# Storing routed results from four buffers behind the w3 loads, logits in portions, values turned two steps later

### Which function is being tuned?

```python
x = x + attn(layernorm(x), weight_qkv, weight_proj)      # 16 heads of 128, 4 key/value groups, causal
x = x + xattn(layernorm(x), ctx, ctx)                    # 32 heads of 16, 8 key/value heads
x = x + ffn(layernorm(x))

def ffn(x):                                              # C = 512, I = 352, E = 8, K = 2
    probs = softmax(xf @ gate_w.T)                       # the logits
    topk_p, topk_i = top_k(probs, K)
    comb = (one_hot(topk_i, E) * topk_p[..., None]).sum(axis=1)
    h = silu(einsum('nc,eic->eni', xf, w1)) * einsum('nc,eic->eni', xf, w2)
    y = einsum('enc,ne->nc', einsum('eni,eci->enc', h, w3), comb)
    return y + silu(xf @ sw1.T) * (xf @ sw2.T) @ sw3.T
```

### What was edited?

Results of routed tiles are kept in four places of `y_s` instead of two, and a slot's results are stored one slot later instead of two, behind the load of the third weight instead of ahead of it. Of the logits, four tiles are made ahead of the steps and three in each of steps 0 to 3; the first tile of the shared expert is turned right after the first logits tile. The picks move to step 4, and the places to step 6. In self-attention `vt` moves from step 9 to step 11. The diff, cut:

```diff
-    plan = {6: ["k"], 7: ["v"], 8: ["q0"], 9: ["vt"], 10: ["q1"], 12: ["q2"], 14: ["q3"]}
+    plan = {6: ["k"], 7: ["v"], 8: ["q0"], 10: ["q1"], 11: ["vt"], 12: ["q2"], 14: ["q3"]}
...
+Y_RING = 4
...
-RANK_STEP = 3
+EARLY_LOGITS, STEP_LOGITS = 4, 3
+def logits_in(i):
+    first = min(TILES, EARLY_LOGITS + STEP_LOGITS * i)
+    return range(first, min(TILES, first + STEP_LOGITS))
+def turns_of(i):
+    return [x for x in range(N_Y) if X_FIRST[x] == i + 1]
...
+LAST_LOGITS = max(i for i in range(N_FFN) if len(logits_in(i)))
+PICK_STEP = LAST_LOGITS + 1
+RANK_STEP = PICK_STEP + 2
...
-        y_s = sbc("y_s", [P, 2, HID])
+        y_s = sbc("y_s", [P, Y_RING, HID])
...
-                if s >= 2:
-                    for q in tiles_of(s - 2):
-                        keep_rows(q)
-                load_piece(2, s + 4)
-            for s in range(N_SLOT - 2, N_SLOT):
-                for q in tiles_of(s):
-                    keep_rows(q)
+                load_piece(2, s + 4)
+                if s >= 1:
+                    for q in tiles_of(s - 1):
+                        keep_rows(q)
+            for q in tiles_of(N_SLOT - 1):
+                keep_rows(q)
...
             turn_for_logits(0)
-            for t in range(1, TILES - TOK_TILES):
+            turn_x(0)
+            for t in range(1, EARLY_LOGITS):
                 turn_for_logits(t)
                 logits(t - 1)
-            turn_x(0)
-            logits(TILES - TOK_TILES - 1)
+            logits(EARLY_LOGITS - 1)
             for i in range(N_FFN):
                 hidden(i)
-                if i == 0:
-                    for t in range(TILES - TOK_TILES, TILES):
-                        turn_for_logits(t)
-                        if t > TILES - TOK_TILES:
-                            logits(t - 1)
-                    logits(TILES - 1)
+                for t in logits_in(i):
+                    turn_for_logits(t)
+                    if t > logits_in(i)[0]:
+                        logits(t - 1)
                 if i:
                     turn_hidden(i - 1)
...
+                if len(logits_in(i)):
+                    logits(logits_in(i)[-1])
+                for n in turns_of(i):
+                    turn_x(n)
                 if i >= 2:
                     results(i - 2)
...
-                if q >= 2:
-                    act.wait_ge(s_ys[q % 2], 16 * (q // 2))
-                act.copy(y_s[:, q % 2, :], ps[:, HY + n % 2, :]).then_inc(s_ya, 1)
+                if q >= Y_RING:
+                    act.wait_ge(s_ys[q % Y_RING], 16 * (q // Y_RING))
+                act.copy(y_s[:, q % Y_RING, :], ps[:, HY + n % 2, :]).then_inc(s_ya, 1)
...
-                if i == 1:
+                if i == PICK_STEP:
                     softmax_and_picks()
```

More of the change, by code:

```diff
@@ L312, in taken_by @@
     return sum((routed(m) is None) == vector for m in range(n + 1))
-TURNS = [("g", t) for t in range(TILES - TOK_TILES)] + [("x", 0)] + \
-        [("g", t) for t in range(TILES - TOK_TILES, TILES)] + [("x", n) for n in range(1, N_Y)]
-RANK_STEP = 3
+EARLY_LOGITS, STEP_LOGITS = 4, 3
[4 more added lines that the diff above has]
+    return [x for x in range(N_Y) if X_FIRST[x] == i + 1]
+TURNS = [("g", 0), ("x", 0)] + [("g", t) for t in range(1, EARLY_LOGITS)]
+for step_n in range(N_FFN):
+    TURNS += [("g", t) for t in logits_in(step_n)] + [("x", x) for x in turns_of(step_n)]
+LAST_LOGITS = max(i for i in range(N_FFN) if len(logits_in(i)))
+PICK_STEP = LAST_LOGITS + 1
+RANK_STEP = PICK_STEP + 2
 def mixed_tile(n):
@@ L457, in build @@
         s_yd = sem("s_yd")
-        s_ys = [sem(f"s_ys{n}") for n in range(2)]
+        s_ys = [sem(f"s_ys{n}") for n in range(Y_RING)]
         s_back = [sem(f"s_back{n}") for n in range(8)]
@@ L645, in keep_rows @@
                 sp.wait_ge(s_ya, q + 1)
-                sp.dma_start(rows_y[row_of(q):row_of(q) + P, :], y_s[:, q % 2, :]).then_inc(s_ys[q % 2], 16)
+                sp.dma_start(rows_y[row_of(q):row_of(q) + P, :], y_s[:, q % Y_RING, :]).then_inc(s_ys[q % Y_RING], 16)
             sp.wait_ge(s_zero, 1)
@@ L861, in _ @@
                                             fn_all[:, t, :], None).then_inc(s_sort, 16)
-            for n in range(2):
-                pool.wait_ge(s_ys[n], 16 * ((N_ROUTED + 1 - n) // 2))
+            for n in range(Y_RING):
+                pool.wait_ge(s_ys[n], 16 * len(range(n, N_ROUTED, Y_RING)))
             for n in range(TOP * TILES):
@@ L1205, in _ @@
             turn_for_logits(0)
-            for t in range(1, TILES - TOK_TILES):
+            turn_x(0)
+            for t in range(1, EARLY_LOGITS):
                 turn_for_logits(t)
                 logits(t - 1)
-            turn_x(0)
-            logits(TILES - TOK_TILES - 1)
+            logits(EARLY_LOGITS - 1)
             for i in range(N_FFN):
                 hidden(i)
-                if i == 0:
-                    for t in range(TILES - TOK_TILES, TILES):
-                        turn_for_logits(t)
-                        if t > TILES - TOK_TILES:
-                            logits(t - 1)
-                    logits(TILES - 1)
+                for t in logits_in(i):
+                    turn_for_logits(t)
+                    if t > logits_in(i)[0]:
+                        logits(t - 1)
                 if i:
                     turn_hidden(i - 1)
-                if i + 1 < N_FFN and X_FIRST[FFN[i + 1].x] == i + 1:
-                    turn_x(FFN[i + 1].x)
+                if len(logits_in(i)):
+                    logits(logits_in(i)[-1])
+                for n in turns_of(i):
+                    turn_x(n)
                 if i >= 2:
@@ L1386, in take_result @@
                 act.wait_ge(s_y, X_LAST[n] + 1)
-                if q >= 2:
-                    act.wait_ge(s_ys[q % 2], 16 * (q // 2))
-                act.copy(y_s[:, q % 2, :], ps[:, HY + n % 2, :]).then_inc(s_ya, 1)
+                if q >= Y_RING:
+                    act.wait_ge(s_ys[q % Y_RING], 16 * (q // Y_RING))
+                act.copy(y_s[:, q % Y_RING, :], ps[:, HY + n % 2, :]).then_inc(s_ya, 1)
             act.wait_ge(s_to, ITEMS)
-            for t in range(4):
+            take_for_logits(0)
+            high_x(0)
+            high_w(0, 0)
+            for t in range(1, EARLY_LOGITS):
                 take_for_logits(t)
-            high_w(0, 0)
-            take_for_logits(4)
-            take_for_logits(5)
             high_w(1, 0)
-            for t in range(6, TILES - TOK_TILES):
-                take_for_logits(t)
-            high_x(0)
             high_w(2, 0)
@@ L1406, in _ @@
                 silu(i)
-                if i == 0:
-                    for t in range(TILES - TOK_TILES, TILES):
-                        take_for_logits(t)
+                for t in logits_in(i):
+                    take_for_logits(t)
                 if ahead is not None:
@@ L1413, in _ @@
                     high_hidden(i - 1)
-                if i + 1 < N_FFN and X_FIRST[FFN[i + 1].x] == i + 1:
-                    high_x(FFN[i + 1].x)
+                for n in turns_of(i):
+                    high_x(n)
                 if i and LOAD_FIRST[FFN[i].load] == i:
@@ L1727, in slots @@
                 dve.tensor_copy(slot_i[:, :], slot_f[:, :]).then_inc(s_tab, 1)
-            for t in range(TILES - TOK_TILES):
+            for t in range(EARLY_LOGITS):
+                normal_row(fn_all[:, t, :], t)
+            low_x(0)
+            for which in range(2):
+                low_w(which, 0)
+            for t in logits_in(0):
                 normal_row(fn_all[:, t, :], t)
             moments(dve, count, res_b[:, BATCH - 1], norm, TILES - TOK_TILES, TOK_TILES, s_var)
[L1732 to L1737, removed]
             low_w(2, 0)
@@ L1745, in _ @@
                     low_w(1, ahead)
+                if i == 0:
+                    roots(dve, count, norm, TILES - TOK_TILES, TOK_TILES, s_pow, 3 * BATCH)
+                for t in logits_in(i + 1):
+                    normal_row(fn_all[:, t, :], t)
                 if i:
                     low_hidden(i - 1)
-                if i + 1 < N_FFN and X_FIRST[FFN[i + 1].x] == i + 1:
-                    low_x(FFN[i + 1].x)
+                for n in turns_of(i):
+                    low_x(n)
                 if i and LOAD_FIRST[FFN[i].load] == i:
```

### Where does the old version spend its time?

One profiled execution on the slowest core, in us unless ns is written; L12 is line 12 of the kernel. 1 busy time (PEld: TensorE's weight loads), 2 busy tenths in 40 slices (PEclk: granted clock), 3 DMA queues, 4 the chain that ended last, 5 costly groups with the idle time before them and its releaser, 6 DMA issues. The chain is left out here.

```text
span 2035.4 us, 28770 instructions
## 1 busy us (share of the span) xinstructions
PE 1882.0 (92%) x9769; PEld 1330.5 (65%) x9769; DVE 1085.9 (53%) x2253; ACT 966.6 (47%) x1789; POOL 261.8 (13%) x751
## 2 busy tenths in 40 slices
PE   6999989998899989988999998998899999899998
PEld 4677667666677667665444443443388998788888
DVE  7433433342433433454677777778645236565656
ACT  3433433343433433333677776776632135565641
POOL 1000000000000000041143242432003200000015
PEclk9999999999899999998899998999969999999999
DMA  3000000000000000000000060000012237667656
GB/s 134 32 1 1 21 33 1 1 2 21 32 1 1 21 1 1 1 11 0 1 6 1 1 238 13 0 0 1 1 45 86 91 106 264 244 244 267 243 193 223
DMA packets 73393, 131.64 MB, mean 65 GB/s; under 512 B 4512, under 2 KB 35232, under 8 KB 73248
## 3 DMA queue, kind: packets, MB, share of 16 engines
q1 hardware_dynamic: 68128, 113.01, 15.7%
q0 software_dynamic: 5120, 16.78, 2.4%
HBM read 96.75 MB, written 33.03 MB: 64 GB/s over the span
## 5 line engine op out<-in xcount | busy, mean ns | idle before, releaser
L1504 DVE TENSOR_REDUCE xmax<-ps 128x1 f32<-128x512 f32 x512 | 329.0, 686 | 114.3 <-PE ps L1066 106.2
L1329 ACT ACTIVATE xp<-ps 128x1024 f32<-128x1024 f32 x256 | 262.9, 1029 | 140.7 <-PE ps L1077 136.8
L1262 ACT ACTIVATE probs<-ps,nmax 128x128 f32<-128x128 f32 (+3 forms) x256 | 135.4, 529 | 313.2 <-DVE nmax L1480 312.4
L1066 PE MATMUL ps<-k,q 64*128 64x512 f32 x496 | 219.2, 483 | 33.0 <-DVE xmax L1504 33.0
L1480 DVE TENSOR_REDUCE nmax<-ps 128x1 f32<-128x128 f32 (+3 forms) x256 | 125.4, 490 | 229.5 <-PE ps L908 223.5
L1066 PEld LDWEIGHTS ps<-k,q 64*128 64x128 f32 x496 | 86.6, 188 | 201.0 <-DVE xmax L1504 162.7
L908 PE MATMUL ps<-k_t,q_t 128*128 128x128 f32 (+3 forms) x512 | 201.0, 476 | 0.0
L1077 PE MATMUL ps<-q3m,k 64*128 64x512 f32 x512 | 183.8, 456 | 0.0
L987 PE MATMUL ps<-pt,v_s 128*128 128x128 f32 (+3 forms) x512 | 159.5, 457 | 22.7 <-ACT v_s L1311 20.9
L149 PE MATMUL ps<-ident,probs 128*128 128x128 f32 x704 | 128.8, 289 | 44.9 <-DVE probs L1488 29.2
L149 PEld LDWEIGHTS ps<-ident,probs 128*128 128x128 f32 x704 | 91.7, 147 | 100.2 <-issue 67.8
(11 more groups left out here) (179 smaller groups left out, 3403.7 us busy)
## 6 DMA issues: line engine op xcount, KB each, us to landing
w_raw<-in_w_t SPq DMA_DIRECT2D x56, 704.0 KB, 6.8
w_raw<-in_w_t SPq DMA_DIRECT2D x28, 768.0 KB, 5.7
rows_x<-w_raw SPq DMA_DIRECT2D x1, 9984.0 KB, 30.1
mixed<-rows_x SPq DMA_DIRECT2D x39, 256.0 KB, 7.3
rows_y<-y_s SPq DMA_DIRECT2D x39, 256.0 KB, 7.1
w_raw<-in_w_qkv_t SPq DMA_DIRECT2D x4, 1536.0 KB, 6.9
res<-in_x SPq DMA_DIRECT2D x4, 1024.0 KB, 12.2
w_raw<-in_w_proj_t SPq DMA_DIRECT2D x4, 1024.0 KB, 5.3
```

The source lines that it names most:

```text
L1066: pe.matmul(ps[:, XS + op[1] % 2, :], q3[half_of(h), (kv + 1) % 2, h // 2, i * P:(i + 1) * P], k3[half_of(h), (kv + 1) % 4, :], start=True ...
L1262: act.activation(probs[:, u % 4, 0:w], ps[:, S_BANK + u % 2, 0:w], ACT.Exp, bias=nmax[:, u % 4:u % 4 + 1], accum_out=rsum[:, u % 4:u % 4 + ...
L1329: act.activation(xp[:, kv % 2, 2 * pair:2 * pair + 2, t, :], ps[:, XST + 2 * (t % 2):XST + 2 * (t % 2) + 2, :], ACT.Exp, scale=X_SCALE).th ...
L1504: dve.tensor_reduce(xmax[:, slot, i, h:h + 1], ps[:, bank + u % 2, :], AX_X, ALU.max, negate=True).then_inc(s_xmax, 1)
```

### What were the times without the change?

| what | value |
|---|---|
| median of 3 runs | 2031.02 us |
| profiled execution, its time / its span | 2037.13 us / 2035.4 us |
| TensorE busy | 1882.0 us (92%) |
| VectorE busy | 1085.9 us (53%) |
| ScalarE busy | 966.6 us (47%) |
| mean granted clock of TensorE | 0.964 |
| moved by DMA | 131.64 MB |
| the chain that ended last: TensorE / VectorE / DMA | 33% / 9% / 2% of the span |

### What happened to the run time?

The edit saved 1.6% of the run time.

The kernel takes 1998.38 us after the change, the median of 4 runs (1997.76 to 2000.27), against 2030.64 us before: a ratio of 0.9839, with a 95% interval from 0.9822 to 0.9856. That is 32 us saved, where the forecast's two terms come to 47; the time lies inside the range, in its slower half.

A forecast was written before the change was run, and what follows sets the result against it. TensorE was taken to bound all three places, its idle time and slow clock being what can be gained. 2031 less 27 for routed slots and 20 for values, logits 0, made 1984 us; predicted 1983 us, range 1966 to 2003.

The forecast's parts named there:

- the forecast's two terms: Savings forecast for the whole kernel: 27 us in the routed slots and 20 us for the values.
- Values, 20 us forecast: Self-attention: turn moved to step 11 removes most of TensorE's 20.9 us wait for the copy; 20 us saved.
- Routed slots, 27 us forecast: Routed slots: four buffers and earlier stores end ScalarE's waits; 27 us saved of 29.5 between 306 and 276.5.
- the way to lose: Routed slots: stores waiting for fresh results hold back following weights, 72 us against 47 saved, 2056 us; slower: 0.04.
- Logits, 0 forecast, 8 either way: Stretch ahead of the steps: eight of twelve tiles move into the steps; 0 counted, between 8 us gained and 8 lost.

### Why was the prediction right in direction and too large in size?

The forecast of 1983 us took 27 us off for the routed slots, 20 for the values and nothing for the logits (its own sum gives 1984); the kernel took 1998.38. The main cause of the gain is the turn of the values. Moved alone from step 9 to step 11 it gave a ratio of 0.9892 (0.9866 to 0.9918). TensorE stood 20.9 us, in 15 places, for the copy of the turned values right behind the turn; in step 11 no product that waits for this copy follows, that wait is zero, and cross-attention begins at 971.5 us (mean of the two kernels run with this move) instead of 990.7 (mean of the six without it): 19.2 us.

1. *Values, 20 us forecast: right.* The prediction's reason was half wrong. It held that the turn would fall into waits for VectorE's weights and that some of the wait would come back. Those waits hardly shrank (29.2 to 28.3 us), and of the 20.9 us hardly any came back. Nor did the product need the values just turned: by the kernel's text it reads those of the running sequence, and the copy fills the other half of `v_s` for the next; it stood still because one counter, `s_te`, counts this copy together with those that the product does read. The turn was moved to a step without such a product. Whether a narrower wait in step 9 would bring the same was not run.

2. *Routed slots, 27 us forecast: this term failed, by its size.* It was the difference between a stretch of 306 us and 276.5 us for 24 undisturbed slots. The 276.5 were right: with four places for results, and the stores issued where they had been, the stage took 276.7, so the waits for a place were the loss, as the prediction said. The 306 were not the slots: cut at their first and last instruction they took 293.8, and the other 12.2 us (8.7 ahead, 3.6 behind) were undisturbed steps of the shared expert. The loss was thus 17.3 us, and the change won 12.3. That the time still lies inside the range is owed to the range's width.

3. *What the stores did not win, 5 us.* The prediction named this as the way to lose, three microseconds in each of 24 slots: stores that wait for a fresh result hold back the following weights in the one ordered queue. The weights are held back, but hardly by a wait: SyncE waited 0.5 us for results in the whole stage. The stores are issued ahead of the loads, and that takes time: the next slot's first two weights are issued 2.85 to 3.78 us after the third weight where the delay counts, instead of 1.16 in the slot compared. And it counts in three places only. By the order of the slots TensorE feels it where a one-tile slot, a two-tile slot and a one-tile slot follow one another, since the buffer that the first of them frees is wanted soonest there; that this order is the reason was not tried. With four places and the old order the stage took 276.7 us, with the new order 279.8, and 281.5 in the whole change; with the new order and two places it took 280.1. So either half frees the places, four places alone do it best, and the new order costs some of the gain. These are single traces; the times of the whole kernels (2017.28 us with four places and the old order, 2019.35 with the new) do not tell them apart.

4. *Logits, 0 forecast, 8 either way: right.* Alone, the logits in portions gave 0.9996 (0.9984 to 1.0008), and 2 to 3 us in their stage. The stretch does leave the low clock sooner: from the last cross-attention product to the routed slots the granted clock rose from 0.89 to 0.94; that the logits' products would pull the clock of the steps down does not show. Part of it is given back because the places of the rows, 7.9 us of VectorE's time, moved from step 3, behind the split of an input, to step 6, ahead of one. There TensorE stood 2.62 us for that input, and the next products ran at a granted clock of 0.50, the lower of the two levels: four of them took 1.38 us, and 0.80 later at the full clock. With the logits' part alone and the places in step 7 the stage took 180.2 us instead of 184.1. The Trainium skill, "TensorE: Matmul & The Clock Gate", section "Part 1: The HAM clock gate", says that the throttled clock is the default and that activity releases it, with 1.2 and 2.4 GHz as its two levels. The trace agrees: 0.50 after the 2.62 us pause, and 1.00 again later in the same step.

The parts add up: 19.2 us for the values, 13.6 for the routed slots (294.2 in the mean of four kernels with the old stores, 280.6 in that of two with the stores as changed) and 2.7 for the logits make 35.5 us, inside the 29 to 36 us that the interval of the whole change allows.

### What carries over to other kernels?

Take the price of a stage from windows cut at its own first and last instruction, not at round times: here twelve microseconds of a neighbour's undisturbed work were counted as loss. When an engine waits for a copy, ask whether the instruction behind the wait reads it: here one counter for several copies held up a product that did not, and moving the copy's producer to a step without such a product cost one line and brought 19.2 of 20.9 us. When a ring of buffers runs short, try more places before moving the stores: a store that is issued ahead of the loads in an ordered queue delays them even if it waits for nothing. The whole change with four places and the stores left where they were was not run; by the stages it would be some 5 us faster (an estimate, 281.5 less 276.7).

### What did the runs show of the hardware?

The unchanged self-attention is not equally long from one execution to the next: in the six kernels that share it, cross-attention began between 987.3 and 996.0 us. From 740 to 970 us the granted clock of TensorE was 0.97 in the two that were earliest, 0.95 in the three latest and 0.96 between; a difference of under 9 us between two single executions is therefore better read from its stage.

After the change an issue of two 256 KB stores by SyncE took 0.95 or 0.96 us for 12 of 14 such pairs, and 1.82 and 2.00 us for the other two, so the delay that they put before the next load is itself not constant; what makes it longer was not tried.
